# Offset convolution by pixel halves in four column groups; SiLU table and batch norm's small operations behind the products M

**Profiler page.** The page is one execution under the profiler, slowest core; times in us unless marked ns, Lnnn a source line. Parts: engine busy times, 40 slices in busy tenths (PEclk is TensorE's granted clock), DMA queues, the critical chain, the costliest instruction groups (busy, mean ns, idle before and its releaser), DMA issues.

```text
span 76.0 us, 1304 instructions; the slowest of 8 cores (75.3 to 76.0 us)
## 1 busy us (share of the span) xinstructions
PE 67.8 (89%) x432; PEld 43.6 (57%) x432; DVE 56.1 (74%) x106; ACT 49.0 (65%) x102; POOL 24.8 (33%) x49
## 2 busy tenths in 40 slices
PE   5999999679999999996999969979999998997940
PEld 2323756454554577773875747748885774754510
DVE  4452888998693087789999999999997278269720
ACT  1569499997332535999899995969941368229500
POOL 7930006883999321171000003334213005002200
DMA  0889999940000000034343000000000000000001
GB/s 6 223 119 251 289 262 231 230 82 9 0 0 4 0 0 0 0 69 114 72 103 70 0 0 0 0 4 0 9 0 0 0 0 0 0 0 0 0 0 35
DMA packets 2902, 4.14 MB, mean 55 GB/s; under 512 B 880, under 2 KB 2448, under 8 KB 2768
## 3 DMA queue, kind: packets, MB, share of 16 engines
q1 hardware_dynamic: 2704, 4.00, 22.7%
q10 hardware_dynamic: 192, 0.06, 0.3%
HBM read 3.21 MB, written 0.07 MB: 43 GB/s over the span
## 4 chain that ended last, share of the span: by engine, by line
PE 60%; DVE 14%; issue 13%; ACT 7%; POOL 2%; POOLq 1%; DVEq 0%
PE PSUM L635 7%; PE PSUM L433 5%; PE PSUM L483 5%; PE PSUM L514 5%; DVE HST L1144 4%; PE PSUM L837 3%; PE PSUM L474 3%; PE PSUM L444 3%; PE PSUM L791 3%; PE PSUM L613 3%; PE PSUM L819 3%; PE PSUM L502 2%; PE PSUM L595 2%; DVE MN L1187 2%; PE PSUM L829 2%
## 5 line engine op out<-in xcount | busy, mean ns | idle before, releaser
L1144 DVE TENSOR_TENSOR_SCAN HST<-DA,DBX 128x512 f32<-128x512 f32 x10 | 12.4, 1236 | 0.5 <-ACT DA L947 0.3
L1093 DVE TENSOR_TENSOR MB<-PSUM,WX 128x1024 f32<-128x1024 f32 x9 | 10.8, 1221 | 1.4 <-ACT WX L871 1.0
L635 PE MATMUL PSUM<-HC,WIDE 128*128 128x256 f32 x40 | 10.2, 382 | 0.0
L613 PE MATMUL PSUM<-BC,SELBC 128*128 128x256 bf16 x40 | 6.8, 273 | 1.4 <-DVE DBX L1130 0.5
L635 PEld LDWEIGHTS PSUM<-HC,WIDE 128*128 128x128 f32 x40 | 6.9, 190 | 1.0 <-DVE HC L1160 0.2
L333 POOL TENSOR_TENSOR HS<-AB,HS 64x256 f16<-64x256 f32 x7 | 4.6, 674 | 7.3 <-DVE HS L1084 7.0
L871 ACT ACTIVATE WX<-PSUM 128x512 f32<-128x512 f32 x9 | 5.3, 597 | 2.6 <-PE PSUM L474 2.6
L1130 DVE TENSOR_TENSOR DBX<-PSUM,U 128x512 f32<-128x512 f32 x10 | 6.7, 667 | 0.0
L433 PE MATMUL PSUM<-WARM 128*128 128x512 bf16 x14 | 5.7, 524 | 0.9 <-POOL WARM L309 0.9
L1155 DVE TENSOR_TENSOR HC<-HST,PSUM 128x512 f32<-128x512 f32 x9 | 6.1, 676 | 0.0
L613 PEld LDWEIGHTS PSUM<-BC,SELBC 128*128 128x128 f16 x40 | 3.4, 97 | 4.5 <-DVE HC L1155 1.2
(11 more groups left out here) (197 smaller groups left out, 148.0 us busy)
## 6 DMA issues: line engine op xcount, KB each, us to landing
WIDE<-in_wide SPq DMA_DIRECT2D x1, 1216.0 KB, 9.7
SMALLW<-in_small SPq DMA_DIRECT2D x1, 416.0 KB, 11.4
DTG<-DT SPq DMA_DIRECT2D x6, 64.0 KB, 2.1
U<-UP SPq DMA_DIRECT2D x6, 64.0 KB, 2.0
SELBC<-in_selbc SPq DMA_DIRECT2D x1, 256.0 KB, 11.1
FIRST<-in_first SPq DMA_DIRECT2D x1, 252.0 KB, 3.3
SELXY<-in_selxy SPq DMA_DIRECT2D x1, 192.0 KB, 4.6
SELPH<-in_selph SPq DMA_DIRECT2D x1, 192.0 KB, 5.6
```

The source lines that it names most:

```text
L613: mm = pe.matmul(bank(to)[:, j * L:(j + 1) * L], SELBC[:, SJ * t + SU * u + j, :], scan_order(BC[:, g, :], g), start=True, stop=True)
L635: mm = pe.matmul(to, WIDE[:, W_SUMC if g < NG else W_SUMH, :], scan_order(HC[:, n % 2, j, :], g), start=(n == 0 and j == 0), stop=last)
L1093: dve.tensor_tensor(MB[:, t % M_RING, :, :], bank(HAT_BANKS[t % 2] + 1, 2).rearrange("p (c n) -> p c n", c=NC2), WX[:, t % 2, :].unsqueeze ...
L1144: dve.tensor_tensor_scan(HST[:, i, :, :].rearrange("p s n -> p (s n)"), DA[:, n % DA_RING, :, :].rearrange("p s n -> p (s n)"), DBX[:, i, ...
```

**Timings so far.**

- median of 3 runs: 77.89 us (77.81 to 77.94)
- the profiled execution's own time: 77.75 us
- its span in the trace, slowest of 8 cores: 76.0 us (75.3 to 76.0)
- TensorE matmul busy: 67.8 us, 89%
- VectorE busy: 56.1 us, 74%
- ScalarE busy: 49.0 us, 65%
- GpSimd busy: 24.8 us, 33%

**Computes.**

```python
def _forward(x, offset_w, offset_b, deform_w, gamma, beta, running_mean, running_var):
    off = _conv2d(x, offset_w, offset_b, S, PAD)          # 18 offset channels: dy, dx of nine taps
    off = off.reshape(N, P, 2, HO, WO)
    dy, dx = (off[:, :, 0], off[:, :, 1])
    ...
    py = dy + ky[None, :, None, None] + hh[None, None, :, None]
    px = dx + kx[None, :, None, None] + ww[None, None, None, :]
    sampled = _bilinear_gather(x, py, px)
    y = jnp.einsum('ncphw,ocp->nohw', sampled, deform_w.reshape(COUT, CIN, P))
    inv = jax.lax.rsqrt(running_var + BN_EPS)
    y = (y - running_mean[None, :, None, None]) * (gamma * inv)[None, :, None, None] + beta[None, :, None, None]
    return y * jax.nn.sigmoid(y)
```

**Patch.** The offset convolution's 256 pixels are taken in two halves of 128. Half h of image b goes to column group 2h + b, so 12 matmuls of 128 pixels in four column groups stand where 6 of 256 pixels in two stood. PY is then put together by two VectorE operations of 128 pixels, the second of which reads partitions 64 to 127 and writes 0 to 63; `py_ready` counts two. ScalarE's load of the SiLU table moves from ahead of the first distances to between the copies WX of taps 6 and 7. VectorE's small operations for batch norm (reciprocal, scale, shift), NBQ, DSUM and ANEG move from ahead of and among the positions to behind the nine products M. The sum VE stays in front.

```diff
@@ TensorE, offset convolution
             for ky in range(3):
-                for b in range(NB):
-                    mm = pe.matmul(bank(B_OFF)[C * b:C * b + C, 0:L], OFFW[:, ky, :], XI[:, b, ky * WW:ky * WW + L],
-                                   start=(ky == 0), stop=(ky == 2))
+                for h in range(NC2):
+                    for b in range(NB):
+                        at, px = HALF * h + C * b, ky * WW + P * h
+                        mm = pe.matmul(bank(B_OFF)[at:at + C, 0:P], OFFW[:, ky, :], XI[:, b, px:px + P],
+                                       start=(ky == 0), stop=(ky == 2))
             mm.then_inc(off_done, 1)
...
-            pe.wait_ge(py_ready, 1)
+            pe.wait_ge(py_ready, NC2)
             pe.wait_ge(first_zero, 5)
             positions(0)
@@ ScalarE
             act.activation(AEXP[:, :], COLS[:, ALOG:ALOG + NA], ACT.Exp).then_inc(aexp_ready, 1)
-            act.preload_act_table_set("silu_and_others")
...
             whole_hats(4)
-            for t in range(6, K2):
+            keep_x(6)
+            act.preload_act_table_set("silu_and_others")
+            for t in range(7, K2):
                 keep_x(t)
@@ VectorE
             dve.tensor_scalar(VE, col(VAR), 1e-5, None, ALU.add).then_inc(bn_ve, 1)
+            dve.wait_ge(ld_early, 16)
+            dve.wait_ge(off_done, 1)
+            for h in range(NC2):
+                px = slice(h * P, (h + 1) * P)
+                dve.scalar_tensor_tensor(PY[0:HALF, px], bank(B_OFF)[HALF * h:HALF * h + HALF, 0:P], COLS[0:HALF, OFFB:OFFB + 1],
+                                         BASE[:, px], ALU.add, ALU.add).then_inc(py_ready, 1)
+            dve.wait_ge(py_ready, NC2)
...
+            dve.tensor_scalar(PYC[:, :], PY[0:HALF, :], -1.0, float(HH), ALU.max, ALU.min).then_inc(pyc_ready, 1)
...
             dve.wait_ge(bn_sd, 1)
             dve.reciprocal(BNI, SD).then_inc(bn_ready, 1)
...
             dve.tensor_reduce(DSUM, COLS[:, DCOL:DCOL + NG], AX.X, ALU.add).then_inc(dsum_ready, 1)
-            dve.wait_ge(ld_early, 16)
-            dve.wait_ge(off_done, 1)
-            dve.scalar_tensor_tensor(PY[0:HALF, :], bank(B_OFF)[0:HALF, 0:L], COLS[0:HALF, OFFB:OFFB + 1], BASE, ALU.add,
-                                     ALU.add).then_inc(py_ready, 1)
-            dve.wait_ge(py_ready, 1)
...
             dve.wait_ge(aexp_ready, 1)
             dve.tensor_scalar(ANEG[:, :], AEXP[:, :], -1.0, None, ALU.mult).then_inc(a_ready, 1)
```

More of the change, by code:

```diff
@@ L1068, in _ @@
             dve.tensor_tensor(PYH[HALF:P, :], PYC[:, :], PYH[0:HALF, :], ALU.subtract).then_inc(pyh_ready, 1)
-            dve.wait_ge(aexp_ready, 1)
-            dve.tensor_scalar(ANEG[:, :], AEXP[:, :], -1.0, None, ALU.mult).then_inc(a_ready, 1)
             for c in range(2):
@@ L1095, in _ @@
                     WX[:, t % 2, :].unsqueeze(1).to_broadcast([P, NC2, NB * L]), ALU.mult).then_inc(m_ready, 1)
+            dve.wait_ge(bn_sd, 1)
+            dve.reciprocal(BNI, SD).then_inc(bn_ready, 1)
+            dve.wait_ge(bn_ready, 1)
+            dve.tensor_tensor(BNS, BNI, col(GAMMA), ALU.mult).then_inc(bn_ready, 1)
+            dve.wait_ge(bn_ready, 2)
+            dve.tensor_tensor(BNM, BNS, col(MEAN), ALU.mult).then_inc(bn_ready, 1)
+            dve.wait_ge(bn_ready, 3)
+            dve.tensor_tensor(BNT, col(BETA), BNM, ALU.subtract).then_inc(bn_ready, 1)
+            for a in range(2):
+                dve.tensor_scalar(NBQ[:, a:a + 1], COLS[0:HALF, BQ + a:BQ + a + 1], -SCORE_SCALE[a], None, ALU.mult)\
+                    .then_inc(nbq_ready, 1)
+            dve.tensor_reduce(DSUM, COLS[:, DCOL:DCOL + NG], AX.X, ALU.add).then_inc(dsum_ready, 1)
+            dve.wait_ge(aexp_ready, 1)
+            dve.tensor_scalar(ANEG[:, :], AEXP[:, :], -1.0, None, ALU.mult).then_inc(a_ready, 1)
             dve.wait_ge(x1_ready, 2)
```

**Effect.**

| | before | after |
|---|---|---|
| median of 4 runs | 77.85 us (77.78 to 77.94) | 77.19 us (77.06 to 77.36) |
| the profiled execution's own time | 77.75 us | 77.36 us |
| span of the slowest core in it | 76.0 us | 75.6 us |
| span over the 8 cores | 75.3 to 76.0 us | 74.5 to 75.6 us |

The account below looks back on a forecast made before the run. The opening's serial chain, from offset convolution to products M, was taken to set the end, with the second SELPH load capping the 0.9 us gain at 0.4: 77.89 - 0.4 = 77.45 us as written, range 76.95 to 77.9.

Parts of the forecast that it names:

- The convolution's term: Offset convolution in the opening: half the columns in twice the groups, 1.4 us, which is 1.0 to 1.1 us less.
- PY's term: VectorE's PY behind the convolution: two pieces take 0.6 us instead of 0.47, PY complete about 0.9 us earlier.
- The step that failed: Positions 2 wait for SELPH's second load, landing at 8.46 us; about 0.4 of 0.9 us reaches products M.
- The step on the moves: Table load fits ScalarE's 1.71 us idle ahead of tap 7's copy; batch norm's small operations neither add nor give time.
- The rival: Weight loads and issue keep the convolution near 2.48 us, second PY operation paid in full: 78.1 us; slower 0.11.

**Why the prediction held in its range, and which step was off.**

The change made the kernel 0.66 us faster, 77.85 to 77.19 us (ratio 0.9912, interval 0.9887 to 0.9937); 77.45 us was forecast, in a range of 76.95 to 77.9 us. (The forecast's sum, 77.89 less 0.4 us, gives 77.49 us and not 77.45 us.) Direction and main mechanism were right; the gain came out half as large again as forecast.

**Main cause.** The offset convolution streams its columns in four column groups at once instead of two. It takes 0.86 us instead of 1.49 us on cores where TensorE runs at its upper clock level, and 1.51 us instead of up to 2.48 us on cores where it is still at the lower one. Those slow cores set the end: in the trace of before, 76.0 us with 2.48 us of convolution, 75.3 us with 1.49 us and the second load of SELPH in time. With 12 matmuls of half the size left in two groups the kernel kept its time (ratio 1.0003), and the convolution took 1.50 us at the upper level; with the convolution and PY changed alone 77.42 us were measured beside 77.91 us (ratio 0.9932); with the moves alone 77.84 us (ratio 0.9986). The Trainium skill, "TensorE: Matmul & The Clock Gate", Packing small matmuls, has matmuls in different tiles of the array run concurrently, at a few nanoseconds each for issue; the trace agrees: at the upper level four start within 0.02 us of each other, and each four 0.11 us behind the last, 24 instructions in 0.86 us.

**The convolution's term was about right.** 1.4 us was forecast, 1.0 to 1.1 us less than the 2.48 us of a slow core; 1.51 us was measured at the lower clock level, 0.97 us less. The forecast didn't see that the 2.48 us were for the most part at the lower level, and that half the cores had 1.49 us, though the other cores of the same trace show it. The gather that it set beside the convolution, 16 matmuls over four groups in 1.07 us, ran at the upper level; by it the new convolution, with the columns of 12 such matmuls, would take 0.80 us, which is near the 0.86 us of the fast cores and not the 1.4 us that was forecast. The Trainium skill, same page, What's actually happening, has the moment of the rise vary from run to run; the traces agree: on core 1 the clock rose at 6.17 us in the execution before the change and at 4.43 us in the one after it, on core 7 at 5.29 and 6.33 us.

**PY's term was a little small.** Two operations of 128 columns took 0.73 us instead of 0.47 us for one of 256; 0.6 us was forecast. One takes 0.35 us for 128 columns and 0.47 us for 256, so by an estimate from these two some 0.23 us don't go with the columns. From slow core to slow core PY was complete 0.70 us earlier (at 7.50 us before, 6.80 us after), not 0.9 us.

**The step that failed: how much of it passes on.** The forecast let 0.4 of 0.9 us through, since on the one core shown the second load of SELPH, the matrix that the matmuls of positions 2 need, landed at 8.46 us, and they can't run ahead of it. The wait is real: in the profiled execution after the change that core was held to 8.54 us, its products M moved by 0.38 us, and it was the slowest, at a time of 77.36 us. That this is so near the forecast 0.4 us is in part luck: that core had gone from the lower to the upper level between the two traces. But it is a wait of cores at the upper clock level, where PY is ready early. A core at the lower level starts positions 1 at 7.92 us and runs positions 2 right behind them, so its whole 0.70 us passes on: second product M at 12.90 us before, at 12.20 us after. And landings differ by core, 3.9 to 5.6 us from the issue in the execution after the change. In that execution the last cores are of two kinds, a late load (second product M at 12.52 us, span 75.6 us) and a slow convolution (12.20 to 12.25 us, 75.3 us); the slowest cores of the other three runs had 75.3 to 75.5 us, so the median, 77.19 us, lies below the time of the profiled one. With the wait removed by a larger first load the cores with an early rise of the clock stood at 11.47 to 11.76 us, yet the time only went to 77.06 us, since the cores at the lower level stood unmoved at 12.20 us.

**The step on the moves was half right.** That the table load fits in its new place was right (ScalarE still idles 0.39 us ahead of the copy for tap 7), and the place of batch norm's small operations makes no measurable difference: with them put back the ratio was 0.9910. But to say that the load's move gives nothing missed a bound in the trace of before: on four of eight cores, those with a convolution of 1.49 us, the first distances start at 7.5 to 7.7 us, right behind the table load. On core 4 they start 1.28 us behind the start of PY; by that they could have started at 7.1 to 7.3 us there. With the convolution alone changed the load held even a core at the lower level, by 0.16 us (distances at 7.92 us, span 75.6 us). Moved together with the small operations, but without the convolution, it gave nothing that can be measured (ratio 0.9986, interval 0.9960 to 1.0011), as the cores that it held were not the slowest; together with the convolution it may be worth 0.1 to 0.2 us (ratio 0.9910 against 0.9932), which the intervals don't settle. The Trainium skill, "ScalarE: Activation LUTs", What ACT_TABLE_LOAD costs, has 1283 ns for the load and about 1380 ns of drain beside it. The 1.28 us agree; no drain shows here, since the distances began 0.02 us behind the load's end (6.62 + 1.28 = 7.90, then 7.92 us).

**The rival didn't come about.** Twice as many weight loads and matmuls could have kept the convolution at 2.48 us. Doubling them in two groups left its 1.49 us, at the upper level, at 1.50 us.

What stays open: how large the table load's and the second SELPH load's shares of the median are, each 0.1 to 0.2 us and inside the intervals.

**What to carry to other kernels.**

Where a matmul has 32 output columns, split its moving columns over the idle column groups: here half the columns in each group took the stage from 1.49 to 0.86 us. Before sizing a gain from one core's rows, compare the same lines on all cores: the time is that of the slowest, and a wait that holds a fast core may never bind on the one that counts. Look for what ends at about the same time as the stage that is shortened, here a table load at 7.4 to 7.9 us and a DMA that lands at up to 8.7 us, as these become the next bounds.

**What the runs showed of the hardware.**

- Behind the same warming matmuls, TensorE reaches its upper clock level at different moments: in one execution the convolution took 1.49 us on four cores, whose clock rose at 3.64 to 4.25 us, and 1.81 to 2.48 us on the others, where the recorded rises stand at 5.11 us or later, while the mean granted clock read 0.998 to 1.000 on every core. A stage so early has to be judged at both paces.
- Work behind the opening is rigid: before and after the change the span is the start of the second product M plus 63.0 to 63.2 us, on every core.
- The same load of 192 KB took 3.9 to 5.6 us from issue to landing on the eight cores of one execution, 1.7 us apart, which is more than the whole gain.
